# A decoder on one core: five key products moved one stage earlier, four scatters in flight, and another order of the shared products

### What does this kernel compute?

```python
x = _layernorm(x + _L0_attn_ref(x, ...))
x = _layernorm(x + _L0_xattn_ref(x, ctx_2048, ctx_2048, L0_xattn_gamma))
x = _layernorm(x + _L0_ffn_ref(x, L0_ffn_Wr, L0_ffn_Wg, L0_ffn_Wu, L0_ffn_Wd, L0_ffn_Wsg, L0_ffn_Wsu, L0_ffn_Wsd))
x = _layernorm(x + _L1_attn_ref(x, ...))
x = _layernorm(x + _L1_xattn_ref(x, ctx_2048, mask_BxS2_bk0, ...))
x = _layernorm(x + _L1_ffn_ref(x, ...))

def _L0_ffn_ref(x, Wr, Wg, Wu, Wd, Wsg, Wsu, Wsd):     # E = 8 experts, K = 2, F = 176, FS = 352
    sg = silu(jnp.einsum('bsd,fd->bsf', x, Wsg))
    su = jnp.einsum('bsd,fd->bsf', x, Wsu)
    shared_out = jnp.einsum('bsf,df->bsd', sg * su, Wsd)
    logits = jnp.einsum('bsd,ed->bse', x, Wr)
    scores = jax.nn.softmax(logits, axis=-1)
    topk_scores, topk_idx = jax.lax.top_k(scores, K)
    w_full = jnp.sum(jax.nn.one_hot(topk_idx, E, dtype=x.dtype) * topk_scores[..., None], axis=-2)
    g = silu(jnp.einsum('bsd,efd->bsef', x, Wg))
    u = jnp.einsum('bsd,efd->bsef', x, Wu)
    out_e = jnp.einsum('bsef,edf->bsed', g * u, Wd)
    routed_out = jnp.einsum('bsed,bse->bsd', out_e, w_full)
    return routed_out + shared_out

def _L1_xattn_ref(hidden_states, memory_tokens, ...):
    ...
    k = (memory_tokens @ wk.T).reshape(B, M, NH, HD)   # the keys of the change
    ...
```

### Which lines change?

`KEYS_EARLY = 5` of the eight key products move to the end of cross attention: two behind its last product with values, three behind the transpose of the last tile but one. They write to PSUM banks of the first pass, ScalarE takes them out and issues their stores, and it waits for these at the end of the block; the weights `wk` go into the buffer of `wv`. One key product is left at the place of the six. The scatters get four semaphores in turn, so four may be in flight. The first shared product of the next chunk goes ahead of a chunk's way down, and VectorE's share of the very first one ahead of the rest of the routing. The four steps of the variance power share one semaphore. Left out below are lists of semaphores and changed counts that follow from this.

```diff
@@ -713,6 +713,7 @@
 
     k.values_rows = nc.dram_tensor("values_rows", (2, T, TILES, 2, P), F32, kind="Internal").ap()
     ROWS_BETWEEN = 9
+    k.keysT = nc.dram_tensor("keysT", (P, 2, NTOK), F32, kind="Internal").ap()
     gamma, wv = sb("gamma", [P, 1]), sb("wv", [P, KD, D])
     xp, rest = many(2, "xp", [P, 3, L], BF16), sb("rest", [P, L])
     front, middle, late, end = (Space(tile) for tile in (free.front, free.middle, free.late, free.rest))
...
@@ -732,6 +733,8 @@
                  for t in range(TILES)]
     staged = [free.rest[:, n * D:(n + 1) * D] for n in range(3)] + [free.front[:, G * D:]] \
         + [free.middle[:, G * D + n * D:G * D + (n + 1) * D] for n in range(2)] + [free.rest[:, at:at + D] for at in free.staging]
+    key_bank = [bank for half in (s_bank[:], pt_bank[:].rearrange("p (a b) c -> p a (b c)", a=2)) for bank in (half[:, 0, :], half[:, 1, :])]
+    wk, keys = wv, [free.middle[:, j * CHUNK:(j + 1) * CHUNK] for j in range(KEYS_EARLY)]
     rows_full, rows_out, rows_kept = sem("b_rows_full"), sem("b_rows_out"), sem("b_rows_kept")
     const, vt_set, gp_steps = sem("b_const_in"), sem("b_vt_set"), sem("b_gp_steps")
     split, vt_done = sem("b_split"), sem("b_vt_done")
...
@@ -755,6 +758,7 @@
     DVE_AHEAD = [(DRAIN, 1), (DRAIN + 1, 0), (DRAIN + 1, 1), (DRAIN + 2, 0), (DRAIN + 2, 1)]
     AHEAD, AHEAD_MAX = len(PE_AHEAD), len(DVE_AHEAD)
     ROWS_AHEAD = [(TILES + (n + 1) // 2, (n + 1) % 2) for n in range(ROWS_BETWEEN)]
+    KEYS_STEP = {STEPS * (TILES + 2) - 2: (0, 1), STEPS * (TILES + 2): (2, 3, 4)}
     ROWS_STEP = {AHEAD: (9, 10), AHEAD + 1: (11, 12), AHEAD + 2: (13, 14), AHEAD + 3: (15,)}
 
     def live(t):
...
@@ -819,6 +823,9 @@
             sp.dma_start(k.resid[:, t:t + 1, :], nd[t % 3][:, 3:4, :]).then_inc(stored[t % 3], 16)
 
         for s in range(TILES + 5):
+            if s == 3:
+                sp.wait_ge(rows_full, TILES)
+                sp.dma_start(wk[:], io["e_wk"]).then_inc(const, 16)
             if live(s - 4):
                 store(s - 4)
             if live(s - 2):
...
@@ -969,6 +976,13 @@
         act.wait_ge(rows_out, t + 1)
         act.dma_start(k.values_rows[:, :, t].rearrange("b s h c -> (b s) (h c)"), staged[t]).then_inc(rows_kept, 16)
 
+    def keys_taken(act, j):
+        n = TILES + j
+        act.wait_ge(rows_full, n + 1)
+        act.activation(keys[j], key_bank[j % 4], ACT.Copy).then_inc(rows_out, 1)
+        act.wait_ge(rows_out, n + 1)
+        act.dma_start(k.keysT[:, j % 2, j // 2 * CHUNK:(j // 2 + 1) * CHUNK], keys[j]).then_inc(rows_kept, 16)
+
     def scalar_between(act, s):
         for t, (slot, _) in enumerate(ROWS_AHEAD):
             if slot == s:
...
@@ -1016,6 +1030,9 @@
                     maxima_out(s - half, half)
             if n == TURN_AT and live(s - 4):
                 turned_out(s - 4)
+            for j in KEYS_STEP.get(step, ()):
+                keys_taken(act, j)
+        act.wait_ge(rows_kept, 16 * (TILES + KEYS_EARLY))
 
     def first_pass(pe, step):
         s, n = divmod(step, STEPS)
...
@@ -1048,6 +1065,18 @@
             pe.wait_ge(free.y_out, TILES)
         for kd in range(KD):
             ins = pe.matmul(values_ps[t], k.ctxT[:, kd, t * P:(t + 1) * P], wv[:, kd, :], start=(kd == 0), stop=(kd == KD - 1))
+        ins.then_inc(rows_full, 1)
+
+    def keys_turned(pe, j):
+        c, h = divmod(j, 2)
+        if j == 0:
+            pe.wait_ge(const, 48)
+            pe.wait_ge(s1_out, STEPS * TILES)
+        if j >= 4:
+            pe.wait_ge(rows_out, TILES + j - 3)
+        for kd in range(KD):
+            ins = pe.matmul(key_bank[j % 4], wk[:, kd, h * P:(h + 1) * P], k.ctxT[:, kd, c * CHUNK:(c + 1) * CHUNK],
+                            start=(kd == 0), stop=(kd == KD - 1))
         ins.then_inc(rows_full, 1)
 
     def tensor_between(pe, s, place):
...
@@ -1126,6 +1155,8 @@
                     turn_maxima(s - half, half)
             if n == TURN_AT and live(s - 4):
                 turn(s - 4)
+            for j in KEYS_STEP.get(step, ()):
+                keys_turned(pe, j)
 
     return (Programs(sync, gpsimd, scalar, vector, tensor),
             Programs(sync_between, gpsimd_between, scalar_between, vector_between, tensor_between))
...
@@ -1266,6 +1297,7 @@
             st.done(dve.tensor_tensor(value, value, parts[j], ALU.subtract))
 
 
+KEYS_EARLY, KEYS = 5, 2 * NCHUNK
 ROW = D + 2
 XSLOTS = 39
 NE, EF, SHARED = 8, 176, 352
...
@@ -1300,9 +1332,8 @@
 
     nc, io, sem = k.nc, k.io, k.sem
     E, F = NE, EF
-    MS, EARLY = 3, 3
+    MS, EARLY, SCATTERS = 3, 3, 4
     rows = [P, P, SHARED - 2 * P]
-    k.keysT = nc.dram_tensor("keysT", (P, 2, NTOK), F32, kind="Internal").ap()
     routed = nc.dram_tensor("routed", (2 * NTOK + XSLOTS * P, D), F32, kind="Internal").ap()
     weights_in, weights_count = k.ahead_in, len(k.ahead)
     old, k.sems = k.sems, []
...
@@ -1372,20 +1402,20 @@
 
         def sync(sp, between):
             def keep_keys(j):
-                sp.wait_ge(keys_out, j + 1)
+                sp.wait_ge(keys_out, j - KEYS_EARLY + 1)
                 sp.dma_start(k.keysT[:, j % 2, j // 2 * CHUNK:(j // 2 + 1) * CHUNK], keys[j][:]).then_inc(keys_kept, 16)
 
             sp.dma_start(wk[:], io["e_wk"]).then_inc(wk_in, 16)
-            for n in range(2):
-                sp.wait_ge(scattered[n], 16 * TILES)
+            for n in range(SCATTERS):
+                sp.wait_ge(scattered[n], 16 * 2 * TILES // SCATTERS)
             for s in range(XSLOTS):
                 if s >= 4:
                     sp.wait_ge(x_turned, s - 3)
                     sp.wait_ge(target_done, s - 3)
                 sp.dma_start(xrow[s % 4][:], k.xrows[s * P:(s + 1) * P, :]).then_inc(x_in[s % 4], 16)
                 between(sp, s)
-                if s in range(24, 36, 2):
-                    keep_keys((s - 24) // 2)
+                if s == 24:
+                    keep_keys(KEYS_EARLY)
             for v in range(4):
                 sp.wait_ge(sent[v], 16 * len(range(v, XSLOTS, 4)))
             for h in range(2 * NCHUNK):
...
@@ -1416,20 +1446,20 @@
             def variance_power(c):
                 u = c % 2
                 gp.wait_ge(mv_done, TPC * (c + 1))
-                gp.tensor_scalar(rstd[u][:], mv[u][:, :, 1], EPS, None, ALU.add).then_inc(eps_done, 1)
-                gp.wait_ge(eps_done, c + 1)
-                gp.tensor_tensor(rstd[u][:], rstd[u][:], k.mhalf[:, 0:TPC], ALU.pow).then_inc(rstd_done, 1)
...
                 gp.tensor_scalar(shift[u][:], shift[u][:], -1.0, None, ALU.mult).then_inc(shift_done, 1)
 
             gp.wait_ge(placed, 2)
             gp.wait_ge(rows_copied, TILES + 2)
             for t in range(TILES):
                 for n in range(2):
-                    if 2 * t + n >= 2:
-                        gp.wait_ge(scattered[n], 16 * t)
+                    if 2 * t + n >= SCATTERS:
+                        gp.wait_ge(scattered[(2 * t + n) % SCATTERS], 16 * ((2 * t + n) // SCATTERS))
                     scatter(t, n)
             for s in range(XSLOTS):
                 send(s)
...
@@ -1467,13 +1497,12 @@
             act.activation(ex[:], ex[:], ACT.Exp).then_inc(exped, 1)
             act.activation(gate[1][:], gate[1][:], ACT.Exp).then_inc(exped, 1)
             for c in range(EARLY):
-                for m in range(MS):
+                for m in range(1 if c else 0, MS):
                     shared_silu(c, m)
                     if c == 0 and m == 1:
-                        keys_taken(0)
-                        keys_taken(1)
-                keys_taken(2 + c)
-            keys_taken(5)
+                        keys_taken(KEYS_EARLY)
+                if c + 1 < EARLY:
+                    shared_silu(c + 1, 0)
             for i in range(XSLOTS + 3):
                 if live(i):
                     act.wait_ge(x_turned, i + 1)
...
@@ -1581,6 +1610,7 @@
                 dve.tensor_copy(place_int[n][:], place[n][:]).then_inc(placed, 1)
             dve.tensor_copy(xr[:, :, D:D + 1], place[1][:].unsqueeze(2)).then_inc(rows_copied, 1)
             dve.tensor_copy(xr[:, :, D + 1:D + 2], token_no.unsqueeze(2)).then_inc(rows_copied, 1)
+            shared_product(0, 0)
             st.done(dve.tensor_tensor(past[:], ends[:].unsqueeze(1).broadcast_to([P, 40, E]),
                                       slot_no.unsqueeze(2).broadcast_to([P, 40, E]), ALU.is_le))
             st.wait()
...
@@ -1594,7 +1624,7 @@
             st.wait()
             dve.tensor_tensor(gate[1][:], gate[1][:], gate[0][:], ALU.mult).then_inc(gated, 2)
             for c in range(EARLY):
-                for m in range(MS):
+                for m in range(MS) if c else range(1, MS):
                     shared_product(c, m)
                     if m == 1 and c >= 1:
                         shared_sum(c - 1)
...
@@ -1660,7 +1690,7 @@
                 if s >= 2:
                     pe.wait_ge(xT_out, s - 1)
                 else:
-                    pe.wait_ge(keys_out, 6)
```

(50 more changed lines are left out.)

### What does the profiler show before the change?

The page is one execution under the profiler, slowest core; times in us unless marked ns, Lnnn a source line. Parts: engine busy times, 40 slices in busy tenths (PEclk is TensorE's granted clock), DMA queues, the critical chain, the costliest instruction groups (busy, mean ns, idle before and its releaser), DMA issues.

```text
span 1180.8 us, 20741 instructions
## 1 busy us (share of the span) xinstructions
PE 1078.4 (91%) x7208; PEld 649.7 (55%) x7208; DVE 787.1 (67%) x1500; ACT 586.2 (50%) x1212; POOL 493.7 (42%) x868
## 2 busy tenths in 40 slices
PE   5899999999998598999978999898998999999997
PEld 3566675555554245777533454576775434545455
DVE  4899977888886331333576696687997465554655
ACT  2666637777778411333277546457784332121210
POOL 6999844666665255233225174473331000000001
PEclk8999999999999799999999999999999999999999
DMA  6965365555562122354513000121000000000000
GB/s 228 302 204 175 113 184 150 150 146 153 156 152 73 36 72 95 113 170 137 157 36 128 6 1 1 37 59 41 11 4 27 1 0 1 9 9 10 9 9 27
DMA packets 82315, 100.10 MB, mean 85 GB/s; under 512 B 13699, under 2 KB 69149, under 8 KB 81533
## 3 DMA queue, kind: packets, MB, share of 16 engines
q1 hardware_dynamic: 75491, 87.02, 25.6%
q0 software_dynamic: 3408, 9.34, 2.2%
q10 hardware_dynamic: 3314, 2.41, 0.6%
HBM read 59.57 MB, written 33.36 MB: 79 GB/s over the span
## 4 chain that ended last, share of the span: by engine, by line
PE 46%; DVE 7%; ACT 6%; DMA 3%; issue 3%; POOL 1%; POOLq 0%; ACTq 0%; DVEq 0%; SPq 0%
PE cps_h L3067 7%; PE cps_h L1675 4%; PE cps_h L2212 4%; DMA xrows<-c_xr,c_place_int 3%; PE cps_o L1694 3%; PE cps_h L3086 3%; DVE d_acc L2083 2%; PE cps_x L3100 2%; PE cps_t L2277 2%; PE cps_h L2698 2%; PE cps_x L3125 1%; PE cps_o L3125 1%; PE cps_t L3086 1%; PE cps_o L3086 1%; ACT e_kbd L2513 1%
## 5 line engine op out<-in xcount | busy, mean ns | idle before, releaser
L2829 POOL TENSOR_SCALAR f_rstd<-f_mv 128x1 f32<-128x1 f32 x16 | 3.8, 240 | 254.6 <-DVE f_mv L2981 254.5
L925 DVE TENSOR_REDUCE b_nm<-a_s 128x4 f32<-128x1024 f32 x64 | 78.1, 1221 | 33.6 <-PE a_s L1032 32.3
L2926 DVE TENSOR_TENSOR f_prod<-f_sg,f_kept 128x512 f32<-128x512 f32 (+1 forms) x48 | 33.2, 692 | 96.5 <-ACT f_kept L2857 92.6
L982 ACT ACTIVATE a_late<-a_qkv 128x512 f32<-128x512 f32 x128 | 76.3, 596 | 40.0 <-PE a_qkv L1080 39.4
L3067 PE MATMUL cps_h<-residT,w_f_w 128*128 128x512 f32 x176 | 82.5, 609 | 3.4 <-DVE f_inner L2963 1.9
L925 DVE TENSOR_REDUCE b_nm<-a_pt 128x4 f32<-128x1024 f32 x64 | 77.0, 1203 | 2.0 <-PE a_pt L1032 2.0
L982 ACT ACTIVATE a_late<-a_y 128x512 f32<-128x512 f32 x128 | 76.3, 596 | 1.9
L2851 ACT ACTIVATE f_sg<-cps_h 128x512 f32<-128x512 f32 (+1 forms) x24 | 14.3, 596 | 125.3 <-PE cps_h L3086 109.3
L1095 PE MATMUL a_o<-a_late,b_vt 128*32 128x256 f32 x1024 | 68.4, 385 | 5.8 <-ACT a_late L982 5.8
L1413 POOL DMA_INDIRECT routed<-c_out,c_target x39 | 37.5, 961 | 69.9 <-ACT c_out L1494 69.6
L2083 DVE SCALAR_TENSOR_TENSOR d_acc<-d_pad,d_cw,d_acc 128x512 f32<-128x512 f32 x72 | 58.4, 815 | 5.0 <-ACT d_acc L1984 3.3
(11 more groups left out here) (445 smaller groups left out, 2898.0 us busy)
## 6 DMA issues: line engine op xcount, KB each, us to landing
kparts<-a_rest SPq DMA_DIRECT2D x48, 192.0 KB, 3.9
a_rest<-a_rest SPq DMA_DIRECT2D x64, 128.0 KB, 3.0
xrows<-in_c_fill SPq DMA_DIRECT2D x13, 387.0 KB, 4.5
c_xrow<-xrows SPq DMA_DIRECT2D x39, 129.0 KB
c_back<-routed SPq DMA_DIRECT2D x16, 256.0 KB, 3.5
a_front<-kparts SPq DMA_DIRECT2D x12, 288.0 KB
a_front<-qparts SPq DMA_DIRECT2D x36, 96.0 KB
qparts<-b_xp SPq DMA_DIRECT2D x48, 64.0 KB, 2.7
```

The source lines that it names most:

```text
L925: dve.tensor_reduce(nm[s % 2][:, 4 * n:4 * n + 4].rearrange("p (g h) -> p g h", h=2), s1[step % 2][:], AX.X, ALU.max, negate=True).then_in ...
L982: act.activation(pr[g % 8][:], s2[g % 2][:], ACT.Exp, scale=SCALE).then_inc(s2_out, 1)
L2926: dve.tensor_tensor(prod[n % 2][at], sg[n % 2][at], up, ALU.mult).then_inc(prod_done, 1)
```

### How long did it take before?

| | us |
|---|---|
| median of 3 runs | 1181.63 (1180.83 to 1181.77) |
| the profiled execution, its own time | 1182.7 |
| the profiled execution, its span | 1180.8 |
| PE busy | 1078.4 (91%) |
| DVE busy | 787.1 (67%) |
| ACT busy | 586.2 (50%) |
| POOL busy | 493.7 (42%) |

### What was expected?

Scatters of token rows were taken to set the slot loop's start, with TensorE bounding the loop behind; 7.3 us there plus 1 at the logits made 8.3 us less, 1173.3 us, range 1169.5 to 1177.5.

### Did it help?

New time over old: 0.9954, so close to no change.

| | before | changed |
|---|---|---|
| median of 19 runs each, us | 1183.27 (1177.36 to 1194.58) | 1177.08 (1170.86 to 1184.74) |
| the profiled execution, its own time, us | 1182.7 | 1173.73 |
| its span, us | 1180.8 | 1171.9 |

The ratio is 0.9954 (95% interval 0.9933 to 0.9976): faster by 0.46%, about 5.4 us of 1183, where 8.3 us were forecast. The executions of one and the same kernel lie 14 to 17 us apart, so a part of this account has to come from the traces.

What follows compares the result with a forecast made beforehand.

Steps and rivals of the forecast that it cites:

- GpSimd's own pace: Scatters at the border of cross attention and experts: with four in flight, one starts every 1.26 us without waiting for landings.
- free just in time: Ahead of the slot loop: TensorE ends early work near 458.5 us, before the last scatter lands at 459.6.
- the idle 9.55 us: TensorE's gap ahead of the last transpose: key products need about 8.7 us there, and the last tile's chain doesn't wait.
- scatters still set the start: Start of the slot loop: the last scatter's landing, 459.6 us, still decides it, narrowly over TensorE, free near 458.5.
- the logits would start at full speed: Routing logits: with products in the gap ahead, they may start at full clock, saving about 1 us.
- nothing would come back at the start of the slot loop: First up products: an idle gap of about 2 us remains ahead of them, so no clock gain is counted there.
- the sum: Whole kernel: 7.3 us at the scatters plus 1 us at the logits, 8.3 us less, giving 1173.3 us.
- passes through whole: From stage to kernel time: all 8.3 us arrive, because the slot loop behind is bound by TensorE.
- The term of 7.3 us: Scatters of token rows: the last lands at 459.6 us instead of 466.88, 7.3 us earlier.
- The strongest way to the other side: Scatter queue lands one after another, no gain; key stores delay last tile's rows and block end 3 us: 1184.6 us; slower 0.04.

Runs made afterwards that it cites:

- third measurement: Changed kernel with TensorE's old order of shared products, 1176.0 us (ratio 0.9896), and changed kernel with one unread matmul behind each of 16 turns, 1176.33 us (0.9901).

### Why was the prediction right in its direction and too high in its size?

The main cause of the measured gain is the start of the loop over expert slots. It waits for the last of 32 scatters of token rows. With four in flight, GpSimd starts one every 1.27 us and never waits for a landing; first start to last landing takes 42.1 us instead of 49.4. Counted from the ranking product of the routing, the first slot's rows are turned at 51.0 us in both traces of the change, at 58.3 and 57.4 in the two of before.

In the traces both halves of the change are needed. With two scatters in flight again and all else changed, TensorE stood idle for 7.5 us, and from the ranking product to the loop's first down product it was 64.4 us, where the whole change has 58.7 and the kernel before 65.1 and 67.4. With four scatters in the kernel before, the rows were there, but TensorE was still at its key products, and this stage took 61.8 us. In time neither half alone moved the kernel: 1182.6 us, a ratio of 1.0001 (0.9973 to 1.0028) to before, and 1183.1 us, 0.9996 (0.9966 to 1.0025). But the whole change, measured again beside them, came to 1181.4 us, 0.9971 (0.9941 to 1.0), so that the time alone does not tell it from its halves.

Point by point:

- That GpSimd's own pace would be left, 1.26 us: right (1.27). The last scatter's landing, forecast 42.2 us after the first start (417.45 to 459.6), came at 42.1. The forecast's own terms, 39.4 and 2.45, add up to 41.9; the 0.3 us more are a slip.
- That TensorE would be free just in time: right. It was done about 57 us after the first logits, as forecast, 3.0 us ahead of the rows (about 2 forecast).
- That five key products fit into the idle 9.55 us without delaying the last tile: right. From the last product with values to the first logits it took 13.29 us, before 13.25.
- That the third part, the next chunk's product ahead of a chunk's way down, matters little was not said but lay in "scatters still set the start": with the old order put back the first turn came at 51.1 us from the ranking product.
- That the logits would start at full speed, worth 1 us: wrong. TensorE was busy up to 393 us, but waited 1.8 and 2.0 us before the logits, and their products ran at a granted clock of 0.53 and took 3.58 us, where it was 0.52 and 3.61 before.
- That nothing would come back at the start of the slot loop: a little did in the first trace (the second up products took 1.18 us instead of 2.35), and the stage was 8.65 us shorter there. But the trace that the sum was built on was a dear one: in the second trace of the kernel before the stage was 2.3 us shorter. The gain of the stage is 6.4 to 8.7 us.
- The step that failed is the sum: 7.3 us at the scatters and 1 us at the logits, which "passes through whole" into the time. Of these 8.3 us the runs showed 5.4 (2.8 to 7.9; ratio 0.9954) and in a second measurement 3.4 (0 to 7.0; 0.9971). The term of 1 us came to nothing, as said above. The term of 7.3 us was read from one trace: there the way from first start to last landing was 49.4 us, in the second trace of the same kernel 48.6, so that 42.1 with the change is 6.5 to 7.4 us less. That this rest did not pass through whole is not shown: 6.5 us lies inside both intervals, 7.3 inside the first. The time of 1177.08 us lies inside the stated range, 0.4 us from its edge; the range was counted from 1181.63 us, the median of three runs, and 19 runs of the kernel before gave 1183.27.

What else differs from trace to trace is above all TensorE's clock in stretches that the change doesn't touch. The work ahead of the change ends anywhere from 397.3 to 404.8 us in eight traces. The turns of the normed rows took 18.6 and 21.8 us in two traces of the kernel before, 20.7 and 21.9 in two of the changed one, 17.4 with the old order; the granted clock there was 1.00 at 17.4 us, 0.91 at 18.6 and 0.75 to 0.77 at 20.7 and more. Behind the turns the traces of the change lost 1.7 and 6.2 us more than those of before. The Trainium skill ("TensorE: Matmul & The Clock Gate", What's actually happening) calls the frame in which the chip watches TensorE "free-running — it doesn't reset when your kernel starts". The traces fit that and do not prove it: the same turns of the same kernel came out 3.2 us apart.

In the runs as a whole the granted clock goes with the time: of the 12 runs of the changed kernel in its second measurement the fastest, 1170.5 us, had a mean of 0.990 and the slowest, 1187.1, one of 0.972. That the clock took back 2 to 3 us on the average because of the change, and not by chance, is not shown: the two measurements' intervals reach from no gain to 0.67%, and the stage's 6.4 us, 0.54%, lie inside both. One thing speaks for more than chance: behind the turns all three traces with two scatters in flight took 562.5 us, all five with four in flight 564.0 to 568.7, at a lower clock in one place or another. No run settles it. A third measurement on another chip, of two variants with nearly the same stage length, gave 0.99, a gain of some 12 us and larger than the stage has; it stays unexplained.

The strongest way to the other side, scatters that land one after another whatever is in flight, didn't come: with starts 1.27 us apart the median time from issue to landing was 2.6 us, 3.0 at most, so about two of them were on their way at once. The Trainium skill ("DMA: Bandwidth & Descriptors", Anatomy of one DMA — SWDGE (gpsimd) path) says that a DMA of this kind takes about 2.0 us and its bytes over 436 GB/s, and that most of the fixed part is the wait for the receipt of the last write. For 132 KB that makes an estimate of 2.3 us, and the trace's 2.6 lies 0.3 above it.

### What carries over to other kernels?

When an engine issues transfers and waits for their landings, compare the time of one issue with the time to landing: here 1.27 and 2.6 us, so two in flight were too few and four never waited; three were not tried. Before such a wait is shortened, look at which engine is due next and take as much work off it, or the gain stays where it is. And when runs of one kernel lie 1% apart, take two traces of it before a sum is built on the stage of one, and judge a change of half a per cent by the length of its own stage, and say that the time as a whole does not resolve it.

### What did the runs show of the hardware that was not expected?

- In the kernel before, the second of the scatters landed only after 4.75 us, and GpSimd stood for 2.46 us; with the key products moved and two scatters in flight its waits so early stayed under 0.7 us. In all three traces with the key products in their old place one scatter took 4.6 to 4.75 us to land, in the five with them moved none took more than 3.0. The cause is open.
- Two waits of TensorE of 1.8 and 2.0 us with one pair of transposes between them, right behind 9 us of dense matmuls at a granted clock of 1.00, were followed by logits at 0.53.
- At the start of the slot loop the first up products took 1.45 us in the two traces in which TensorE had idled for 0.8 us or less ahead of the first slot, and 1.9 to 2.7 us in the six in which it had idled for 2.4 to 7.5 us.
- The turns of the normed rows ran at the full clock in one trace with TensorE busy for 12.4 of 17.5 us, and at 0.75 in another with the same instructions.
- The kernel before took 1183.5 us (median of 29) on one chip and 1188.0 (median of 14) on another.
